# Attention's inverse-root statistics in four parts, the second MLP's steps moved by a turn, the bias copy moved into the first MLP

## The diff under test

`finish_stats_alone` can run in four parts: part 0 makes the variance (7 operations), part 1 the first guess and the first Newton step (5 operations), parts 2 and 3 one Newton step each (3 operations). For attention's norm the chain over tiles 20 to 31 moves from turn 10 to the starts of turns 5, 6, 7 and 8, one part each. For m1 the whole chain over 24 tiles at turn 34 becomes four parts over 16 tiles at the ends of turns 26 to 29; the chain at turn 37 now covers 12 tiles instead of 4. m1's steps 0 to 4 stand behind turns 34, 35, 36, 38 and 39 instead of 35, 36, 37, 39 and 40. GpSimd's copy of the attention bias moves from the front of the block to behind m0's fifth GpSimd step. The new argument `beside` is left at its default. In the diff unchanged operations of the helper that are only indented are cut.

```diff
-def finish_stats_alone(dve, s, tiles, n, sem, base):
+def finish_stats_alone(dve, s, tiles, n, sem, base, parts=(0, 1, 2, 3), beside=None):
...
+    def wait(count):
+        if beside is not None:
+            beside(dve)
+        dve.wait_ge(sem, base + count)
+
+    if 0 in parts:
+        dve.tensor_tensor(diff, mean_even, mean_odd, ALU.subtract).then_inc(sem, 1)
...
+        wait(6)
+        dve.tensor_tensor(var, var, quarter, ALU.add).then_inc(sem, 1)
+    if 1 in parts:
+        wait(7)
+        dve.tensor_scalar(root.bitcast(whole), var.bitcast(whole), 1, None, ALU.logical_shift_right).then_inc(sem, 1)
+        wait(8)
+        dve.tensor_scalar(root.bitcast(whole), root.bitcast(whole), -1.0, float(0x5f3759df), ALU.mult, ALU.add).then_inc(sem, 1)
     for turn in range(3):
-        dve.wait_ge(sem, base + 9 + 3 * turn)
-        dve.tensor_tensor(diff, root, root, ALU.mult).then_inc(sem, 1)
...
+        if turn + 1 in parts:
+            wait(9 + 3 * turn)
+            dve.tensor_tensor(diff, root, root, ALU.mult).then_inc(sem, 1)
...
-    dve.wait_ge(sem, base + 18)
+    if 3 in parts:
+        dve.wait_ge(sem, base + 18)
...
-        m1_finished = {34: (slice(0, 24), 0), 37: (slice(24, 28), 18), 40: (slice(28, 32), 36)}
+        m1_finished = {26 + part: (slice(0, 16), 0, (part,)) for part in range(4)}
+        m1_finished |= {37: (slice(16, 28), 18, (0, 1, 2, 3)), 40: (slice(28, 32), 36, (0, 1, 2, 3))}
...
-        def finish_tiles(dve, tiles, base):
-
-            dve.wait_ge(m0["measured"], tiles.stop // 4)
-            finish_stats_alone(dve, stats, tiles, C, s_sum, base)
-            dve.scalar_tensor_tensor(offset[:, tiles], stats.mean[:, tiles], -1.0, stats.rstd[:, tiles], ALU.mult, ALU.mult)               .then_inc(offset_ready, 1)
+        def finish_tiles(dve, tiles, base, parts=(0, 1, 2, 3)):
+
+            if 0 in parts:
+                dve.wait_ge(m0["measured"], tiles.stop // 4)
+            finish_stats_alone(dve, stats, tiles, C, s_sum, base, parts)
+            if 3 in parts:
+                dve.scalar_tensor_tensor(offset[:, tiles], stats.mean[:, tiles], -1.0, stats.rstd[:, tiles], ALU.mult, ALU.mult)\
+                   .then_inc(offset_ready, 1)
...
-        m1_behind = {35: (0,), 36: (1,), 37: (2,), 39: (3,), 40: range(4, quads + 3)}
+        m1_behind = {34: (0,), 35: (1,), 36: (2,), 38: (3,), 39: (4,), 40: range(5, quads + 3)}
...
-                pool.wait_ge(loaded["attn"], counts["attn"])
-                pool.tensor_copy(bias[:, :, :], bias_raw[:, :, :].rearrange("p m h -> p h m")).then_inc(prepared, 1)
...
                     for n in m0_in_front.get(k, ()):
                         m0["pool"](pool, n)
+                        if n == quads // 2:
+                            pool.wait_ge(loaded["attn"], counts["attn"])
+                            pool.tensor_copy(bias[:, :, :], bias_raw[:, :, :].rearrange("p m h -> p h m")).then_inc(prepared, 1)
...
-                    if k == 10:
-                        finish_tiles(dve, at_rest, 18)
+                    if 5 <= k < 9:
+                        finish_tiles(dve, at_rest, 18, (k - 5,))
...
-                        tiles, base = m1_finished[k]
-                        dve.wait_ge(rows_ready, TILES)
+                        tiles, base, parts = m1_finished[k]
+                        dve.wait_ge(rows_ready, min(tiles.stop, TILES))
                         dve.wait_ge(measured, tiles.stop)
-                        finish_stats_alone(dve, stats, tiles, C, m1_stats, base)
+                        finish_stats_alone(dve, stats, tiles, C, m1_stats, base, parts)
```

More of the change, by code:

```diff
@@ L146, in finish_stats_alone @@
     whole = mybir.dt.int32
[L147 to L159, removed]
@@ L160, in finish_stats_alone @@
-    for turn in range(3):
-        dve.wait_ge(sem, base + 9 + 3 * turn)
-        dve.tensor_tensor(diff, root, root, ALU.mult).then_inc(sem, 1)
[L163 to L166, removed]
-    dve.wait_ge(sem, base + 18)
+    def wait(count):
+        if beside is not None:
+            beside(dve)
+        dve.wait_ge(sem, base + count)
@@ new lines, in finish_stats_alone @@
+    if 0 in parts:
+        dve.tensor_tensor(diff, mean_even, mean_odd, ALU.subtract).then_inc(sem, 1)
+        dve.tensor_tensor(s.mean[:, tiles], mean_even, mean_odd, ALU.add).then_inc(sem, 1)
+        dve.tensor_tensor(var, s.raw[:, tiles, 2], s.raw[:, tiles, 5], ALU.add).then_inc(sem, 1)
+        wait(3)
+        dve.scalar_tensor_tensor(quarter, diff, 0.25, diff, ALU.mult, ALU.mult).then_inc(sem, 1)
+        dve.tensor_scalar(var, var, 1.0 / n, LN_EPS, ALU.mult, ALU.add).then_inc(sem, 1)
+        dve.tensor_scalar(s.mean[:, tiles], s.mean[:, tiles], 0.5, None, ALU.mult).then_inc(sem, 1)
+        wait(6)
+        dve.tensor_tensor(var, var, quarter, ALU.add).then_inc(sem, 1)
@@ new lines, in finish_stats_alone @@
+    if 1 in parts:
[3 more added lines that the diff above has]
+        dve.tensor_scalar(root.bitcast(whole), root.bitcast(whole), -1.0, float(0x5f3759df), ALU.mult, ALU.add).then_inc(sem, 1)
+    for turn in range(3):
+        if turn + 1 in parts:
+            wait(9 + 3 * turn)
+            dve.tensor_tensor(diff, root, root, ALU.mult).then_inc(sem, 1)
+            wait(10 + 3 * turn)
+            dve.scalar_tensor_tensor(quarter, diff, -0.5, var, ALU.mult, ALU.mult).then_inc(sem, 1)
+            wait(11 + 3 * turn)
+            dve.scalar_tensor_tensor(s.rstd[:, tiles] if turn == 2 else root, quarter, 1.5, root, ALU.add, ALU.mult)\
+               .then_inc(sem, 1)
```

## The program it belongs to

```python
# block 0, end
h2 = _layernorm(x, n2_g, n2_b)
x = x + gelu(h2 @ w1 + b1) @ w2 + b2                      # the first MLP, "m0"
# block 1: attention in windows of 8x8 with 12 heads, then an MLP
h = _layernorm(x, ln1_w, ln1_b)
qkv = windows(h) @ qkv_w + qkv_b
attn = softmax(q @ k.T * hd ** -0.5 + rpb_table[rel_idx])
x = x + (attn @ v) @ proj_w + proj_b
m = _layernorm(x, ln2_w, ln2_b)
x = x + gelu(m @ mlp_w1 + mlp_b1) @ mlp_w2 + mlp_b2       # the second MLP, "m1"
# block 2 begins with a layer norm of x, then four recurrences (GRU)
```

## Where the time went without the edit

| what | value |
|---|---|
| median of 3 runs | 1062.33 us |
| profiled execution, its span | 1060.9 us, 1058.9 us |
| TensorE busy (matmul) | 967.3 us, 91% |
| VectorE, ScalarE, GpSimd busy | 579.7, 470.4, 289.7 us |
| granted TensorE clock, mean | 0.982 |
| attention's turns (first and last residual add, L858) | 229.1 to 375.2 us, 32 adds |
| chain of small operations in turn 10 (12 tiles) | 229.50 to 235.97 us |
| chain of small operations in turn 34 (24 tiles) | 346.98 to 352.82 us |
| window 229 to 234 us: TensorE busy, granted clock | 4.77 of 5.00 us, 1.00 |
| window 234 to 239 us | 2.20 of 5.00 us, 0.67 |
| window 239 to 244 us | 5.00 of 5.00 us, 0.65 |
| window 254 to 300 us: TensorE, VectorE, GpSimd busy | 44.18, 35.17, 39.91 of 46.00 us |
| window 348 to 353 us: TensorE busy, granted clock | 1.28 of 5.00 us, 0.87 |
| window 353 to 358 us | 3.18 of 5.00 us, 0.50 |
| window 358 to 363 us | 5.00 of 5.00 us, 0.61 |

### Its profile

How to read it: one execution, slowest core, us unless ns; L and a number is a source line. 1 busy time by engine, 2 the same in 40 slices (tenths; PEclk the granted TensorE clock), 3 DMA queues, 4 the chain that set the end, 5 groups by cost and what they waited for, 6 DMA issues and landing times. The chain is left out here.

```text
span 1058.9 us, 48906 instructions
## 1 busy us (share of the span) xinstructions
PE 967.3 (91%) x21430; PEld 709.5 (67%) x21430; DVE 579.7 (55%) x2280; ACT 470.4 (44%) x1448; POOL 289.7 (27%) x704
## 2 busy tenths in 40 slices
PE   4999989979999797899999999999999999887898
PEld 3999867757777575666666666666666666575566
DVE  5544573587777757445544554444555455575441
ACT  0212355567887546444444444344444444422153
POOL 1000021278888410111111111233333333310020
PEclk9999999999999898899999999999999999999999
DMA  6400000000000000000000000000000000032201
GB/s 228 125 1 1 1 24 1 2 2 2 3 2 3 2 1 1 17 22 27 21 27 22 22 27 21 27 21 22 27 22 27 16 5 4 4 103 41 41 16 45
DMA packets 21310, 27.14 MB, mean 26 GB/s; under 512 B 9807, under 2 KB 19273, under 8 KB 20969
## 3 DMA queue, kind: packets, MB, share of 16 engines
q1 hardware_dynamic: 17894, 20.85, 7.0%
q10 hardware_dynamic: 3204, 3.17, 1.2%
HBM read 20.66 MB, written 1.57 MB: 21 GB/s over the span
## 5 line engine op out<-in xcount | busy, mean ns | idle before, releaser
L1173 PE MATMUL bank<-gru_w,x_norm_t 128*16 128x96 f32 x4096 | 154.1, 247 | 0.0
L1283 ACT ACTIVATE scratch<-bank 128x96 f32<-128x96 f32 x256 | 64.3, 251 | 174.4 <-PE bank L1179 174.4
L1341 DVE TENSOR_TENSOR scratch<-scratch,bank 128x96 f32<-128x96 f32 x256 | 65.1, 254 | 139.9 <-ACT scratch L1283 139.9
L1179 PE MATMUL bank<-gru_w,scratch 128*16 128x96 f32 x4096 | 135.3, 249 | 0.7
L1179 PE MATMUL bank<-gru_w,work 128*16 128x96 f32 x4096 | 135.2, 249 | 0.0
L1179 PEld LDWEIGHTS bank<-gru_w,scratch 128*16 128x16 f32 x4096 | 74.2, 95 | 61.3 <-DVE scratch L1348 58.8
L1348 DVE TENSOR_TENSOR scratch<-bank,work 96x64 f32<-96x64 f32 x256 | 56.5, 221 | 103.3 <-PE bank L1225 103.3
L1219 PE MATMUL bank<-pick,scratch 128*32 128x64 f32 x1536 | 80.1, 231 | 27.7 <-DVE scratch L1341 17.9
L1219 PEld LDWEIGHTS bank<-pick,scratch 128*32 128x32 f32 x1536 | 38.7, 108 | 93.4 <-DVE scratch L1341 93.3
L1173 PEld LDWEIGHTS bank<-gru_w,x_norm_t 128*16 128x16 f32 x4096 | 95.5, 97 | 0.1
L1179 PEld LDWEIGHTS bank<-gru_w,work 128*16 128x16 f32 x4096 | 76.6, 96 | 25.2
(11 more groups left out here) (183 smaller groups left out, 1895.0 us busy)
## 6 DMA issues: line engine op xcount, KB each, us to landing
dead_early<-in_mix_full SPq DMA_DIRECT2D x36, 144.0 KB
arena<-in_x_nat ACTq DMA_DIRECT2D x4, 384.0 KB, 5.7
x<-in_x_win SPq DMA_DIRECT2D x1, 1536.0 KB
out_x<-x SPq DMA_DIRECT2D x8, 192.0 KB, 1.9
scratch<-in_mix_full SPq DMA_DIRECT2D x10, 144.0 KB
x_norm_t<-in_mix_full SPq DMA_DIRECT2D x10, 144.0 KB
work<-in_mix_full SPq DMA_DIRECT2D x8, 144.0 KB
dead_early<-in_gru_wih SPq DMA_DIRECT2D x2, 432.0 KB, 5.2
```

Of the source, the lines that this page charges most:

```text
L1173: pe.matmul(out[32 * c:32 * c + IMAGES, :], x_norm_t[:, s if c < 2 else TOK - 1 - s, :], gru_wx[:, c, gate * C:(gate + 1) * C], start=True ...
L1179: op = pe.matmul(out[32 * c:32 * c + IMAGES, :], state[:, c, :], gru_wh[:, c, gate * C:(gate + 1) * C], start=start, stop=stop, skip_group ...
L1283: act.activation(reset, R_PS, ACT.Sigmoid).then_inc(factors_ready, 1)
L1341: dve.tensor_tensor(gated, reset, N_PS, ALU.mult).then_inc(gated_ready, 1)
```

## A guess before measuring

TensorE was taken to set the pace in attention's steady turns, at 4.51 us a turn. The terms 9 + (8 - 5) - 5 - 1.1 = +5.9 on 1062.3 gave 1068 us, 8 times in 10 between 1053 and 1076.

## On the chip

The kernel now needs 0.52% more time.

The changed kernel took 1068.09 us (median of 20 runs, 1060.18 to 1072.86), the kernel before 1064.91 us (20 runs in the same sessions, 1057.53 to 1068.3). The ratio is 1.0052, 95% interval 1.0031 to 1.0072: some 5.5 us slower, 3.3 to 7.7 by the interval. The two medians alone lie 3.2 us apart. The profiled executions have spans of 1067.2 and 1058.9 us; they differ by more than that, 8.3 us.

The account below looks back on a forecast made before the run.

Parts of the forecast that it names:

- The way: Whole kernel: slower by 5.9 us, 1068 us; chances 0.42 slower, 0.33 within 0.5%, 0.25 faster by over 0.5%.
- Second set of parts: Turns 26 to 29: parts take 15.5 us, less 3.6 idle time and 2.7 tolerated lateness, so 9 us lost.
- VectorE's idle time: Turns 26 to 29: 0.91 us idle before each turn's first bias add, 4 times, absorbs 3.6 us of the parts.
- the tolerated lateness: Turns 26 to 29: VectorE may run some 2.7 us late before TensorE waits, taken off the loss.
- First set of parts: Turns 5 to 8: 8 us lost, with more idle time there, against 5 given back by removing turn 10's block.
- The tail: Behind turn 34: removing its chain's block and starting the second MLP a turn earlier gain 5 us, not 8.4.
- partly empty turns: Turns 34 to 36: row scaling and softmax latency keep them partly empty, so the tail gains 5 us, not 8.4.
- The bias copy: Ahead of the first MLP: GpSimd's copy no longer delays L102, 1.33 us instead of about 0.2; 1.1 us saved.
- The way to the other side: Parts fit gaps and VectorE's idle time, both blocks vanish, 5 + 5 + 1.1 us, 1051; chance of over 0.5% faster 0.25.

## Review

### Why the prediction was right

The forecast was 1068 us, slower by 5.9 us, and the kernel took 1068.09 us, a ratio of 1.0052 (1.0031 to 1.0072). The way was right, and so was the cause. Of the sizes, all four terms came out larger than forecast, two on either side, and cancelled: that the sum fits so closely is luck. So is the match of 1068 with 1068.09, as the kernel before, taken as 1062.3 us from three runs, was 1064.91 us over twenty.

**The main cause.** The small operations of the inverse root were put behind each turn's reciprocal on VectorE, and it is that reciprocal that lets GpSimd start its three products of the turn. A small operation that starts beside a product lasts until the product ends, 0.95 to 1.48 us instead of 0.17, and three products in a row catch three dependent operations. The turns from 27 to 35 took 46.25 us instead of 35.50. Run in the same turns ahead of the reciprocal instead, the same operations cost next to nothing: 36.33 us, and the kernel took 1051.2 us (ratio 0.9909, 0.9881 to 0.9936). Over both sets of parts that is 9.9 + 7.3 = 17.2 us less by the stretches of the traces, and 1.4% by the ratios. With the chain put back whole into turn 34 and the second MLP's steps where they had been, the kernel was as fast as before (0.999, 0.9963 to 1.0017).

**Second set of parts, forecast 9 us lost, measured 10.75.** The four parts were forecast to take 4.1, 4.0, 3.7 and 3.7 us; the trace has about 4.0, 4.0, 3.6 and 3.7, 15.4 in all (first start to the next turn's bias add). What was mis-sized is how much of that is absorbed. The forecast took off 6.3 us: 3.6 for VectorE's idle time and 2.7 for lateness that TensorE was to tolerate. Only 15.4 - 10.75 = 4.6 us were absorbed. VectorE's idle time in these turns fell from 8.0 to 4.2 us, near the first figure, so it is the tolerated lateness that mostly didn't come. Why isn't shown; beside the waits for the bias add that the forecast looked at, TensorE waited three times for the residual add (0.74, 0.74 and 0.73 us). It also ran part of the time at half clock, its matmuls 3.5 us longer. The forecast had left this out, but it is no further loss: VectorE waited for no engine from 309.7 to 342 us, so a faster TensorE would have stood longer.

**First set of parts, forecast 8 us lost against 5 given back, +3 net, measured +3.98.** Cut at TensorE's value product of turn 10, ahead of the place where the whole chain stood before, the two halves show (the windows view as above; first the kernel before, then the changed one):

```profile
203.12:227.79 24.67, 22.03 (x334) 15.39 (x333) 19.42 (x35) 16.29 (x42) 20.03 (x16) 1.00 0.01 2
227.79:246.60 18.81, 15.60 (x226) 11.66 (x226) 16.10 (x41) 11.01 (x28) 12.38 (x11) 0.82 0.01 2
```

```profile
199.06:232.48 33.42, 29.14 (x334) 19.75 (x333) 30.61 (x54) 16.48 (x42) 19.21 (x16) 0.74 0.01 2
232.48:246.52 14.04, 13.06 (x226) 9.71 (x226) 10.31 (x22) 11.02 (x28) 12.78 (x11) 1.00 0.01 2
```

Lost up to turn 10: 33.42 - 24.67 = 8.75 us. Given back behind it: 18.81 - 14.04 = 4.77 us. Both are near the forecast, but the 8 us was reached by two errors that cancelled. The parts were to take 15.5 us. They took 2.9, 4.0, 1.6 and 3.0 us, 11.6 in all, since two operations of a part can slip in ahead of the product:

```profile
217.55 0.11 DVE L171 TENSOR_TENSOR stats_tmp<-stats_tmp 128x12 f32<-128x12 f32 x1
217.69 0.17 DVE L173 SCALAR_TENSOR_TENSOR stats_tmp<-stats_tmp 128x12 f32<-128x12 f32 x1
217.90 1.33 DVE L175 SCALAR_TENSOR_TENSOR stats_tmp<-stats_tmp 128x12 f32<-128x12 f32 x1
```

(VectorE of the changed kernel in turn 7; GpSimd's product starts at 217.71 and ends at 219.20.) And less of them was absorbed, 2.8 us instead of 7.5.

TensorE's idle time doesn't show this loss: over turns 4 to 13 it stood 47.46 - 42.20 = 5.3 us against 43.48 - 37.63 = 5.9. Its busy time rose by 4.6 us, with the granted clock down from 0.92 to 0.82. After a first wait for VectorE, of 2.11 us, it ran at half clock through a second one, of 1.37 us, and on to turn 8: the granted clock from 207.09 to 223.91 is 0.50 (TensorE's timeline, changed kernel):

```profile
207.09 2.21 PE L987 MATMUL bank<-dead_early 96*96 96x288 f32 x4 [2.11 <-DVE gru_w L847]
...
214.58 2.23 PE L987 MATMUL bank<-dead_early 96*96 96x288 f32 x4 [1.37 <-DVE gru_w L847]
```

The same matmuls take 1.21 us at full clock. The two waits are for the copy out of PSUM that stands behind the part in VectorE's list, a wait that the forecast hadn't looked at. Still, the slow clock is little of the loss. From 199.24 to 230.67 us VectorE waited for TensorE only twice, 1.18 and 0.20 us, so by these waits a faster TensorE could have saved at most some 1.4 of the 8.75 us. And with the second MLP's half put back TensorE was at half clock for a shorter time in turns 4 to 13 (busy 41.14 us instead of 42.20), which took the same 47.46 us.

**The tail, forecast 5 us gained, measured 6.6.** All of the slow clock came back (busy 59.39 to 55.97 us, clock 0.92 to 1.00: 3.4 us) and 3.2 us of standing. Two new waits for GpSimd's product are part of what was not got back: 1.57 us in turn 36, one of the partly empty turns that the forecast named (34 to 36), and 1.11 us in turn 38, behind them. Whether the gain comes from the missing chain of turn 34 or from the earlier steps isn't separated.

**The bias copy, forecast 1.1 us gained, measured 2.9 in the trace.** The first variance operation fell from 1.33 to 0.17 us as forecast. On top of it TensorE didn't fall to half clock at the MLP's start (its first up-projection took 2.74 us instead of 4.33): its busy time over the stretch fell by 1.7 us (53.13 to 51.46), and it stood 1.2 us less. That is what the forecast left out; the traces show it in all four executions with the copy moved, against one of the kernel before. By times alone, the copy moved by itself gave 0.9989 (0.9963 to 1.0015), which can't be told from nothing.

Sum as forecast: 9 + 3 - 5 - 1.1 = +5.9. As measured: 10.75 + 3.98 - 6.63 - 2.88 = +5.2. The terms that were too small on the losing side (1.8 and 1.0) were met by those too small on the gaining side (1.6 and 1.8).

**The way to the other side** was that the parts find gaps between the products and fit into VectorE's idle time, 1051 us. As made, they didn't. Ahead of the reciprocal they did, and the kernel took 1051.2 us.

### What to carry to other kernels

Work that is cut into small pieces to fit an engine's idle time has to be costed at the place where it will run, not at the duration that it had elsewhere: look at what the neighbouring engine runs at that moment, and whether the ends of the two engines' operations coincide. Where one engine's instruction releases the other's long operation, put pieces that contend with it ahead of the release; here moving two such sets of 18 operations ahead of the reciprocals was worth 17 us by the stretches, 1.4% by the ratios. And neither TensorE's idle time nor its busy time at half clock says by itself what was lost: look at whether the engine that it waits for ever stood. Here VectorE hardly did, so the slow matmuls mostly filled time in which TensorE would have waited.

### What the runs showed that was not expected

- Shorter waits went with a longer stretch of low clock. With waits of 2.11 and 1.37 us, 6 us of matmuls between them, TensorE's granted clock was 0.50 for 16.82 us (207.09 to 223.91), while in the kernel before one wait of 2.85 us was followed by 5.90 us at 0.52 (236.80 to 242.70). Nor does the wait alone settle it: with only the bias copy moved, the same wait in turn 10 was followed by full clock, 1.08 us for the matmuls that took 1.97 in the kernel before, and turns 4 to 13 took 43.06 us instead of 43.48.
- GpSimd's products keep their 1.47 us (at most 1.52) beside VectorE's small operations, while these grow from 0.17 to as much as 1.48 us: the loser was nearly always the small operation.
- The untouched remainder differed by up to 4.3 us between profiled executions (646.9 to 651.1 us), nearly as much as the change itself. One pair of traces would have misjudged the sum; stretch by stretch, the traces agree better where the work is the same: 63.18 to 63.19 us for turns 13 to 27 in all five, and within 0.4 us where the granted clock differed (43.06 and 43.48 us for turns 4 to 13 with turn 10's chain, 66.38 to 66.74 us behind turn 35 with turn 34's).
